# One transfer for the first query weights, the input and the key weights, in an attention and feed-forward layer on eight cores

## What was changed

The first pair's query weights (448 KB) and the tile with input and key weights (384 KB) become one tensor in memory and one transfer of 832 KB into one tile `early`; the first pair's weights take the last slot of `wa_raw`, so that the two lie side by side. The fold and the key product, and the splits of both, now wait for this one transfer. Of the dummy matmuls ahead of the first fold two are left of three, and the two behind it are gone. Both halves of the input are split by ScalarE (high) and VectorE (low); GpSimd, which did the second half, does none.

```diff
--- before.py
+++ after.py
@@ -56,7 +56,7 @@
 WB_O, WB = 2 * LORA, 2 * LORA + 2 * HID
 
 
-def layer(nc, xw_in, x_in, line_in, wa, wb, wff, out):
+def layer(nc, first_in, x_in, line_in, wa, wb, wff, out):
     with ExitStack() as ctx:
         def sb(name, shape, dt=F32):
             return ctx.enter_context(nc.sbuf_tensor(name, shape, dt))
@@ -80,14 +80,15 @@
         k_raw, k_swap = (sb(n, [P, NT, ROPE]) for n in ("k_raw", "k_swap"))
         mhalf = sb("mhalf", [P, 2])
 
-        wa_raw = sb("wa_raw", [P, A_SLOTS, WA])
+        early = sb("early", [P, A_SLOTS * WA + XW])
+        wa_raw = early[:, 0:A_SLOTS * WA].rearrange("p (s w) -> p s w", s=A_SLOTS)
+        xw = early[:, A_SLOTS * WA:A_SLOTS * WA + XW]
         wb_raw = sb("wb_raw", [P, B_SLOTS, WB])
         ff_raw = sb("ff_raw", [P, F_SLOTS, WF])
         a_hi, a_lo = (sb(f"a_{n}", [P, NC, NH, P], F32R) for n in ("hi", "lo"))
         b_hi, b_lo = (sb(f"b_{n}", [P, NP, HID], F32R) for n in ("hi", "lo"))
         ff_hi, ff_lo = (sb(f"ff_{n}", [P, NL + ND, WF], F32R) for n in ("hi", "lo"))
 
-        xw = sb("xw", [P, XW])
         xt = xw[:, 0:NC * S].rearrange("p (c s) -> p c s", c=NC)
         wkvat = xw[:, NC * S:XW].rearrange("p (c d) -> p c d", c=NC)
         xt_hi, xt_lo = (sb(f"xt_{n}", [P, NC, S], F32R) for n in ("hi", "lo"))
@@ -133,8 +134,8 @@
         ht_ps = out_ps
 
 
-        line_loaded, xw_loaded, x_loaded = (sem(f"{n}_loaded") for n in ("line", "xw", "x"))
-        wa_loaded = [sem(f"wa{s}_loaded") for s in range(NP)]
+        line_loaded, first_loaded, x_loaded = (sem(f"{n}_loaded") for n in ("line", "first", "x"))
+        wa_loaded = [first_loaded] + [sem(f"wa{s}_loaded") for s in range(1, NP)]
         wb_loaded = [sem(f"wb{s}_loaded") for s in range(NP)]
         ff_loaded = [sem(f"ff{i}_loaded") for i in range(NL + ND)]
         stored = sem("stored")
@@ -168,6 +169,10 @@
         gu_done, tanh_ready, gated, h_ready, h_hi_ready, h_lo_ready, dn_done = (
             sem(n) for n in ("gu_done", "tanh_ready", "gated", "h_ready", "h_hi_ready", "h_lo_ready", "dn_done"))
 
+        def slot(s):
+
+            return (s - 1) % A_SLOTS
+
         def a_fold(to, s):
 
             return to[:, :, 2 * s:2 * s + 2, 0:LORA]
@@ -189,7 +194,7 @@
             return fold_bank(s)[:, 0:NC * P].rearrange("p (c h l) -> p c h l", c=NC, h=2)
 
         def rope_of_raw(s):
-            return wa_raw[:, s % A_SLOTS, WA_PE:WA].rearrange("p (c h d) -> p c h d", c=NC, h=2)
+            return wa_raw[:, slot(s), WA_PE:WA].rearrange("p (c h d) -> p c h d", c=NC, h=2)
 
         def gu_of(parts, g, c, j):
 
@@ -223,7 +228,7 @@
                 if s >= A_SLOTS:
                     sp.wait_ge(a_done, s - A_SLOTS + 1)
                     sp.wait_ge(pe_lo_ready, s - A_SLOTS + 1)
-                sp.dma_start(wa_raw[:, s % A_SLOTS, :], wa[s]).then_inc(wa_loaded[s], 16)
+                sp.dma_start(wa_raw[:, slot(s), :], wa[s - 1]).then_inc(wa_loaded[s], 16)
 
             def load_b(s):
                 if s >= B_SLOTS:
@@ -237,8 +242,7 @@
                     sp.wait_ge(late_lo_ready, 1)
                 sp.dma_start(ff_raw[:, i % F_SLOTS, :], wff[i]).then_inc(ff_loaded[i], 16)
 
-            load_a(0)
-            sp.dma_start(xw[:, :], xw_in).then_inc(xw_loaded, 16)
+            sp.dma_start(early[:, (A_SLOTS - 1) * WA:], first_in).then_inc(first_loaded, 16)
             for s in range(1, A_SLOTS):
                 load_a(s)
             load_b(0)
@@ -285,8 +289,8 @@
                     for h in range(2):
                         at = (c * 2 + h) * LORA
                         last = nc.tensor.matmul(fold_bank(s)[:, at:at + LORA],
-                                                wa_raw[:, s % A_SLOTS, h * HID + c * P:h * HID + (c + 1) * P],
-                                                wa_raw[:, s % A_SLOTS, WA_K + h * LORA:WA_K + (h + 1) * LORA],
+                                                wa_raw[:, slot(s), h * HID + c * P:h * HID + (c + 1) * P],
+                                                wa_raw[:, slot(s), WA_K + h * LORA:WA_K + (h + 1) * LORA],
                                                 start=True, stop=True)
                 last.then_inc(a_done, 1)
 
@@ -295,8 +299,8 @@
                 pe.wait_ge(wa_loaded[s], 16)
                 for h in range(2):
                     last = nc.tensor.matmul(b_ps[h * LORA:(h + 1) * LORA, HID:2 * HID],
-                                            wa_raw[:, s % A_SLOTS, WA_K + h * LORA:WA_K + (h + 1) * LORA],
-                                            wa_raw[:, s % A_SLOTS, h * HID:(h + 1) * HID], start=True, stop=True)
+                                            wa_raw[:, slot(s), WA_K + h * LORA:WA_K + (h + 1) * LORA],
+                                            wa_raw[:, slot(s), h * HID:(h + 1) * HID], start=True, stop=True)
                 last.then_inc(at_done, 1)
 
             def turn_fold(s):
@@ -409,10 +413,8 @@
             pe.wait_ge(row_ready, 1)
             nc.tensor.matmul(spread_ps[:, 0:ROW], ones[:, :], row[:, :], start=True, stop=True)\
                 .then_inc(spread_done, 1)
-            keep_busy(3, t_ps[0])
+            keep_busy(2, t_ps[0])
             fold_a(0)
-            keep_busy(2, t_ps[0])
-            pe.wait_ge(xw_loaded, 16)
             for t in range(NT):
                 for c in range(NC):
                     last = nc.tensor.matmul(ckv_ps[:, t * P:(t + 1) * P], xt[:, c, t * P:(t + 1) * P], wkvat[:, c, :],
@@ -591,8 +593,9 @@
 
 
             act.dma_start(line[:, :], line_in).then_inc(line_loaded, 16)
-            act.wait_ge(xw_loaded, 16)
-            copy(xt_hi[:, 0, :], xt[:, 0, :]).then_inc(xt_hi_ready[0], 1)
+            act.wait_ge(first_loaded, 16)
+            for c in range(NC):
+                copy(xt_hi[:, c, :], xt[:, c, :]).then_inc(xt_hi_ready[c], 1)
             fold_hi(0)
             act.wait_ge(ckv_done, 1)
             for t in range(NT):
@@ -749,8 +752,9 @@
             last.then_inc(row_ready, 1)
             dve.wait_ge(spread_done, 1)
             nc.vector.tensor_copy(spread[:, :], spread_ps[:, 0:ROW]).then_inc(spread_ready, 1)
-            dve.wait_ge(xt_hi_ready[0], 1)
-            low(xt_lo[:, 0, :], xt[:, 0, :], xt_hi[:, 0, :]).then_inc(xt_lo_ready[0], 1)
+            for c in range(NC):
+                dve.wait_ge(xt_hi_ready[c], 1)
+                low(xt_lo[:, c, :], xt[:, c, :], xt_hi[:, c, :]).then_inc(xt_lo_ready[c], 1)
             fold_lo(0)
             dve.wait_ge(ssq_ready, 1)
             nc.vector.tensor_scalar(msq[:, :], ssq[:, :], 1.0 / LORA, RMS_EPS, ALU.mult, ALU.add).then_inc(msq_ready, 1)
@@ -914,10 +918,6 @@
             nc.gpsimd.affine_select(out=mask[:, P:2 * P], in_=mask[:, P:2 * P], compare_op=ALU.is_ge, fill=MASKED,
                                     base=0, pattern=[[-1, P]], channel_multiplier=1).then_inc(mask_ready, 1)
             rope_parts(0)
-            pool.wait_ge(xw_loaded, 16)
-            keep(xt_hi[:, 1, :], xt[:, 1, :]).then_inc(xt_hi_ready[1], 1)
-            pool.wait_ge(xt_hi_ready[1], 1)
-            low(xt_lo[:, 1, :], xt[:, 1, :], xt_hi[:, 1, :]).then_inc(xt_lo_ready[1], 1)
             pool.wait_ge(msq_ready, 1)
             pool.wait_ge(mhalf_ready, 1)
             nc.gpsimd.tensor_tensor(rms[:, :], msq[:, :], mhalf[:, :], ALU.pow).then_inc(rms_ready, 1)
@@ -969,10 +969,10 @@
     wkvat = np.asarray(L0_attn_Wkva).T.reshape(NC, P, P).transpose(1, 0, 2).reshape(P, NC * P)
     line = np.concatenate([np.asarray(L0_attn_cos), np.asarray(L0_attn_sin),
                            np.asarray(L0_attn_kv_a_norm_weight).reshape(1, LORA)], axis=1)
-    shared = {"line": line, "wa": wa, "wb": wb, "wff": np.concatenate([gu, dn], axis=0)}
+    shared = {"line": line, "wa": wa[1:], "wb": wb, "wff": np.concatenate([gu, dn], axis=0)}
     cores = []
     for b in range(N_CORES):
-        own = {"xw": np.concatenate([xs[b].reshape(S, NC, P).transpose(2, 1, 0).reshape(P, NC * S), wkvat], axis=1),
+        own = {"first": np.concatenate([wa[0], xs[b].reshape(S, NC, P).transpose(2, 1, 0).reshape(P, NC * S), wkvat], axis=1),
                "x": xs[b].reshape(NT, P, HID).transpose(1, 0, 2)}
         cores.append({f"{name}_dram": laid(a) for name, a in {**own, **shared}.items()})
 
```

## The computation

```python
q = (x @ Wq.T)                       # 16 heads of 128 plain + 64 rotated
q_nope, q_pe = q[..., :128], q[..., 128:]
ckv = x @ Wkva.T                     # 64 compressed + 64 rotated key
kv = rms_norm(ckv[..., :64], kv_a_norm_weight) @ Wkvb.T   # k_nope 128, v 128 per head
q_pe = q_pe * cos + rotate_half(q_pe) * sin; k_pe = k_pe * cos + rotate_half(k_pe) * sin
scores = einsum('bhqd,bhkd->bhqk', [q_nope, q_pe], [k_nope, k_pe]) * 192 ** -0.5   # causal
out = softmax(scores) @ v
x = layernorm(x + out @ Wo.T)
x = layernorm(x + (silu(x @ w_gate.T) * (x @ w_up.T)) @ w_down.T)
```

## Baseline

| | us |
|---|---|
| median of 3 runs | 83.82 (83.31 to 84.14) |
| the profiled execution, its own time | 84.07 |
| its span, slowest core (5) | 82.2 |
| spans of the 8 cores | 81.0 to 82.2 |
| TensorE busy in the span | 75.5 (92%) |
| VectorE, ScalarE, GpSimd busy | 50.5, 43.6, 40.6 |
| from issue to landing, `xw` (384 KB), core 5 | 6.6 |
| from issue to landing, `wa_raw` (448 KB), median of 8 | 8.1 |

### One profiled run, no edit

One profiled execution on the slowest core, in us unless ns is written; L12 is line 12 of the kernel. 1 busy time (PEld: TensorE's weight loads), 2 busy tenths in 40 slices (PEclk: granted clock), 3 DMA queues, 4 the chain that ended last, 5 costly groups with the idle time before them and its releaser, 6 DMA issues.

```text
span 82.2 us, 1742 instructions; the slowest of 8 cores (81.0 to 82.2 us)
## 1 busy us (share of the span) xinstructions
PE 75.5 (92%) x589; PEld 66.7 (81%) x589; DVE 50.5 (61%) x181; ACT 43.6 (53%) x148; POOL 40.6 (49%) x78
## 2 busy tenths in 40 slices
PE   4994999999999999999999999999999999999900
PEld 4993899996978969889797975989877899999800
DVE  3410764747838867878696996424445387993660
ACT  3201454785898796987989896310306127332000
POOL 5051698070499275191613418962089999100220
PEclk9999999999999999999999999999999999999996
DMA  0899999899972974029050700071000000000011
GB/s 0 280 185 267 307 279 324 319 340 285 259 293 21 309 242 145 0 35 372 13 155 0 263 0 0 0 211 52 0 0 0 0 0 0 0 0 4 8 64 64
DMA packets 3755, 10.47 MB, mean 127 GB/s; under 512 B 417, under 2 KB 674, under 8 KB 3746
## 3 DMA queue, kind: packets, MB, share of 16 engines
q1 hardware_dynamic: 3744, 10.36, 41.0%
q10 hardware_dynamic: 2, 0.00, 0.0%
HBM read 10.09 MB, written 0.26 MB: 126 GB/s over the span
## 4 chain that ended last, share of the span: by engine, by line
PE 81%; DMA 8%; DVE 3%; issue 2%; POOLq 1%; POOL 1%; ACT 1%; SPq 0%
DMA xw<-xw_dram 8%; PE t_ps L341 8%; PE o_ps L356 6%; PE b_ps L366 6%; PE q_ps L271 6%; PE q_ps L272 5%; PE q_ps L273 5%; PE s_ps L330 4%; PE s_ps L271 4%; PE s_ps L272 3%; PE s_ps L273 3%; PE o_ps L271 2%; PE a_ps L287 2%; PE b_ps L297 2%; PE o_ps L273 2%
## 5 line engine op out<-in xcount | busy, mean ns | idle before, releaser
L884 POOL TENSOR_SCALAR prob<-prob,rrow 128x128 f32<-128x128 f32 (+1 forms) x32 | 13.1, 426 | 19.0 <-DVE rrow L700 18.9
L554 ACT ACTIVATE prob<-prob,nmax 128x128 f32<-128x128 f32 (+1 forms) x32 | 14.2, 446 | 3.9 <-DVE nmax L693 3.9
L693 DVE CUSTOM_DVE_ANT_0 prob<-s_ps,mask 128x128 f32<-128x128 f32 (+1 forms) x32 | 9.8, 354 | 1.8 <-PE s_ps L273 1.8
L872 POOL TENSOR_TENSOR ff_lo<-ff_raw,ff_hi 128x512 fp32r<-128x512 f32 x7 | 9.0, 1289 | 0.6
L903 POOL TENSOR_TENSOR rstd<-vareps,mhalf 128x1 f32<-128x1 f32 x4 | 2.2, 550 | 12.7 <-DVE vareps L724 12.7
L271 PE MATMUL q_ps<-xt_hi,a_hi 128*128 128x256 f32 x28 | 8.0, 285 | 0.1
L272 PE MATMUL q_ps<-xt_lo,a_hi 128*128 128x256 f32 x28 | 7.9, 282 | 0.0
L273 PE MATMUL q_ps<-xt_hi,a_lo 128*128 128x256 f32 x28 | 7.9, 281 | 0.0
L341 PE MATMUL t_ps<-ident,prob 128*128 128x128 f32 x48 | 7.0, 282 | 0.0
L341 PEld LDWEIGHTS t_ps<-ident,prob 128*128 128x128 f32 x48 | 5.1, 140 | 1.6 <-issue 1.6
L330 PE MATMUL s_ps<-kt,q 128*128 128x128 f32 x32 | 6.2, 275 | 0.0
(11 more groups left out here) (191 smaller groups left out, 232.9 us busy)
## 6 DMA issues: line engine op xcount, KB each, us to landing
wa_raw<-wa_dram SPq DMA_DIRECT2D x8, 448.0 KB, 8.1
ff_raw<-wff_dram SPq DMA_DIRECT2D x6, 512.0 KB, 4.9
wb_raw<-wb_dram SPq DMA_DIRECT2D x8, 320.0 KB, 4.5
xw<-xw_dram SPq DMA_DIRECT2D x1, 384.0 KB, 6.6
x_tok<-x_dram SPq DMA_DIRECT2D x1, 256.0 KB, 5.5
out_dram<-y SPq DMA_DIRECT2D x2, 128.0 KB, 1.7
line<-line_dram ACTq DMA_DIRECT2D x1, 0.8 KB
```

Of the source, the lines that this page charges most:

```text
L554: last = nc.scalar.activation(prob[:, i, h, cols], prob[:, i, h, cols], ACT.Exp, bias=nmax[:, i, h, t:t + 1], scale=-1.0, accum_out=rowsum ...
L693: last = nc.vector.tensor_tensor_reduce(out=prob[:, i, h, cols], in0=s_ps[h][:, cols], in1=mask[:, (1 - t) * P:2 * P], scale=-SCALE, scala ...
L872: return nc.gpsimd.tensor_tensor(to, of, high.bitcast(F32), ALU.subtract)
L884: last = nc.gpsimd.tensor_scalar(prob[:, i, h, cols], prob[:, i, h, cols], rrow[:, i, h, t:t + 1], 1.0, ALU.mult, ALU.mult)
```

## Expected

TensorE was taken to bound the kernel nearly everywhere, fed by two transfers in the first 8 us. 83.8 us less 0.3 for the earlier query product, less what other cores lose, gave 83.7, no change; range 82.9 to 84.7.

## Measured

Change in run time: +3.8%.

The changed kernel takes 86.78 us (median of 4 runs, 86.73 to 87.42) against 83.86 us (83.31 to 84.14): a ratio of 1.0375 with a 95% interval of 1.0303 to 1.0446, so slower. In its profiled run (86.84 us) the spans of the cores spread from 80.9 to 85.1 us, where they lay between 81.0 and 82.2 before. The slowest is core 0, and the page is of that core. From it: head, busy time, granted clock, chain, two groups of matmuls, one issue.

A forecast was written before the change was run, and what follows sets the result against it.

The forecast's parts named there:

- the one on the clock: TensorE idle from about 5.0 us to the joined landing: near 1.8 us of idle probably stays at 2.4 GHz.
- The prediction's own way to slower: Joined transfer lands no earlier than 7.8 us, fold's 0.8 us on top, some half-clock time: 84.8 us; slower had chance 0.23.
- The sum that held: Behind the joined landing T, fold, splits and key product: first query product near T + 2.05 us instead of T + 1.28.
- the splits of the input, which were to fit beside the fold: Behind the joined landing: four input splits of 0.4 us each fit beside the fold.
- The landing: Joined first transfer, same bytes and one issue fewer ahead: estimated at 6.3 to 7.0 us, against 7.8 on core 5.
- cores with an early landing gain nothing: Early cores, held by a later query weight transfer (10.94 us on core 7), gain nothing and may lose some tenths.

## Review

### Why the prediction was wrong

The forecast was 83.7 us, no change, 82.9 to 84.7. The kernel took 86.78, against 83.86 before. "Landing" below is the start of the first matmul that waits for the first load: the fold in the changed kernel, the input's product with the key weights before.

**The main cause.** The change takes the first fold and three dummy matmuls out of the time before the first load lands. TensorE then stands idle from about 5.2 us until the landing, and on most cores it works behind the landing at 1.2 GHz instead of 2.4: the fold takes 1.97 us instead of 1.10, and the first query products start 0.21 us apart instead of 0.12. With the idle filled by 11 more dummies, and nothing else altered, the kernel took 84.59 us and had no half-rate query product on any core. With the transfers left as they were and only TensorE's order and dummies altered, it took 87.13 us. The two runs show that what TensorE does ahead of the landing makes most of the loss, 2.2 of 2.9 us, and that the transfer and the new division of the splits do not.

**The step that failed** was the one on the clock: "an idle of near 1.8 us probably stays at 2.4 GHz", because before, TensorE had been nearly idle for 1.2 us on core 5 and the granted clock read 1.00. That reading was right for that core: its key product behind the idle took 1.16 us, full rate. Carried over to the changed kernel it failed; half rate came on six of eight cores and cost 2.82 us on the slowest. Two things were overlooked.

First, the column does not show that the rate starts low, so it hid that the rate had only just risen. Core 1 of the kernel before has 1.00 throughout, while its matmuls run at two rates (timeline of TensorE, and the stretch that covers it):

```profile
1.18 2.93 PE L278 MATMUL t_ps<-warm 128*128 128x256 f32 x12 [1.18 <-DVE warm L733]
...
5.18 1.71 PE L287 MATMUL a_ps<-wa_raw 128*128 128x64 f32 x8
6.70 0.48 PE L278 MATMUL t_ps<-warm 128*128 128x256 f32 x2
7.01 1.05 PE L418 MATMUL t_ps<-xw 128*128 128x128 f32 x8
```

```profile
4.00:6.80 2.80, 2.80 (x15) 2.80 (x15) 0.36 (x1) 0.40 (x1) 1.48 (x3) 1.00 0.97 185
```

Twelve dummies in 2.93 us is one per 0.24 us, the lower level, and the fold at 5.18 is still there for most of its 1.71 us; on cores 3 and 4 the fold at 4.7 us takes 1.00. The twelve dummies take 2.93 us on every core. So TensorE starts at 1.2 GHz on every core and rises, in the kernel before, somewhere between about 4 and 6.6 us, not at the same moment on all. The Trainium skill (TensorE: Matmul & The Clock Gate, "What's actually happening") says that the default state is the throttled one, that activity releases it, and that the point of release varies because the chip's monitor does not start anew with the kernel. The rows agree as to the low start and the varying rise; none shows the reason. The Trainium skill's same page ("Seeing it yourself") warns that clock events in traces are unreliable, and the 1.00 beside half-rate matmuls on core 0 of the changed kernel bears that out.

Secondly, the dummies and the fold were not spare work laid over a clock that was already up. They were the work during which it rose: before, TensorE was at work almost without a break from 1.2 us to between 5.9 and 7.2 on every core. In the changed kernel it stops at about 5.2. Four cores then started the fold at the lower level, two started it at the higher one and fell about a microsecond later, two escaped. With 11 more dummies the fold ran at full rate on all eight. The length of the idle just before the fold does not sort them: core 4 waited 0.54 us and was slow, core 6 waited 0.52 and was not. What does sort them stays open. That the chip's monitor runs on its own time is the reading that fits what the Trainium skill says there, but no run here shows it. The kernel before may be near the edge too: in one of its later executions, of 85.19 us, a core took 83.3 us at a granted clock of 0.980, like the cores that fell here, but of that execution there is no trace.

**What half rate cost.** From the landing to the second pair's query products the slowest core of the changed kernel, core 0, took 8.40 us and core 6, at full rate, 5.58: 2.82 us. The prediction's own way to slower, 84.8 us, had this mechanism in it and gave it "some time", 0.2 us by its sum, beside 0.8 us for the fold and a landing as late as before. It was under-sized: on core 0 the stretch at 1.2 GHz lasts beyond 13.2 us and holds the fold, the key product, the first twelve query products and part of the next fold. And as the metric is the slowest of eight cores, one such core is enough.

**The sum that held.** At full rate the first query product starts 2.10 us after the landing (5.69 to 7.79 on core 6), forecast 2.05. The path was only in part the forecast one: the splits of the input, which were to fit beside the fold, take VectorE 1.29 us for the two low parts, and these end last, at 7.41 us. The landing came at 5.7 to 7.3 us, forecast 6.3 to 7.0. The forecast also said that cores with an early landing gain nothing, because a later transfer of query weights holds them. Core 6 was not held: its second pair's products came at 11.27 us instead of 11.85, and its span fell from 81.7 to 80.9 us. On core 0, before and after, the account closes: landing 0.36 us earlier (7.38 to 7.02), fold and splits behind it 0.86 more (5.58 against 4.72), half rate 2.82 more, in all 3.32 us; the span of that core grew by 3.4.

**What the joining is worth by itself.** ScalarE's first split of the input marks when the load is there. In one profile each of three kernels with the joined transfer (the changed one, and it with 3 or 11 more dummies) it starts at 6.38 us in the mean of all cores, in three with two transfers at 6.77. That is 0.4 us earlier, but the three means with two transfers lie 0.5 us apart among themselves (6.59 to 7.09), so it is a rough figure. Against it stand 0.86 us of fold and split that now come behind the landing. That leaves a loss of about 0.5 us before the slowest core is picked. The kernel with the idle filled still lost 1.5% (0.7 to 2.2%) of the time before. In its profile the slowest core, 0, had no dummies past the landing worth counting (split of the input at 7.22 us, fold at 7.25); on others they did delay the fold, by 0.5 us on core 4 and by 1.5 us on core 2 (5.25 and 6.75), but those cores ended earlier. The rest of the 1.5% was not taken apart. The new division of the splits costs little: with the old one and the fold moved behind the wait, a core at full rate had its first query product 2.04 us after the landing, against 2.10.

### What to carry to other kernels

Before work is moved behind a wait, look at what TensorE did during that wait. Here real work and dummies ahead of the first data were what kept its clock up behind the landing, and taking them out cost more than the move saved. A fixed count of dummies has to reach to the landing: three more, to about 5.8 us, left five of eight cores with a stretch at half rate; eleven more left none. Read the rate from the spacing of equal matmuls on every core, not from the granted clock alone. A first load that lets some work start early is better split off than joined, if, as here, the joined one lands only some 0.4 us sooner and the early work is 0.9 us long.

### What the runs showed of the hardware

The granted clock can read 1.00 over a stretch in which TensorE runs at 1.2 GHz. In the changed kernel core 0 has query products 0.21 us apart at 1.00, while core 7 of the same execution reads 0.53 for the same spacing. In the profiles here the column shows a fall from full rate and not the low rate from which a core starts: it is 1.00 on every core over the first twelve dummies (2.93 us, half rate) and on the cores whose fold still runs at half rate, and it drops on cores 5 and 7, whose fold ran at full rate (1.10 us).

Half rate can last long though TensorE has work. Core 4 of the changed kernel was busy 6.99 of 7.00 us from its landing at 5.7 us, and its query products were still 0.21 us apart at 11.7; no matmul before them shows it at full rate.

A short idle can be followed by a fall, and a longer one by none. With only the three dummies dropped, core 3 stood idle for 1.11 us and fell 1.3 us after that idle ended. In the kernel before, core 5 stood idle for 1.18 us and stayed at full rate; with the fold moved and the transfers left alone, another core stood idle for 1.75 us and stayed there too.
